# An eight-core convolution and mixture-of-experts kernel: gates by tanh, image 0's tokens between its first steps, the last down projections and mixes carried over an image border

## The chip, the cores and the metric

The kernel runs on all 8 cores of one Trainium2 chip. Each core takes 4 of the 32 images, and no core talks to another. The metric is the device time of the slowest core, in microseconds (us); the median of three runs of the kernel before is 512.67 us.

Engines are called PE (TensorE's matmuls), DVE (VectorE), ACT (ScalarE), POOL (GpSimd) and SP (the engine that only issues DMAs here). Each runs its own instruction stream in order and waits for the others on semaphores.

## The reference, cut to what matters

```python
# L0: convolution 64 -> 64 channels, 3x3, on fake-quantized data
amax = max(|x|) over images, rows and columns, per channel      # over all 32 images
xq   = clip(round(x * 127 / amax)) * amax / 127
wq   = clip(round(w / mean|w|), -1, 1) * mean|w|
y    = conv(xq, wq) + bias
# L1: per image, a token is a pixel with 64 channels
t      = group_norm(y, 32 groups) * gn_scale + gn_bias
probs  = softmax(t @ Wg)                                        # 8 experts
gates  = top 2 of probs, divided by their sum                   # 0 for the others
routed = sum over e of gates[e] * ((silu(t @ w1[e] + b1[e]) * (t @ w3[e] + b3[e])) @ w2[e] + b2[e])
shared = (silu(t @ sw1 + sb1) * (t @ sw3 + sb3)) @ sw2 + sb2
out    = y + routed + shared
```

## The kernel before

**Layout.** Partition (a, c) holds channel c of the rows of parity a, so that 64 channels fill 128 partitions; an image is then 128 x 1568. It is cut in 4 tiles of 392 columns. A **step** is one tile with one of nine experts (the shared one first): 36 steps an image, numbered k = 0 to 35. Steps 0 to 3 are the shared expert on the four tiles; then come tile 0 with its eight routed experts, tile 1, and so on.

**One step.** PE runs 8 up matmuls into PSUM (`up_g`, `up_u`, L1255), ACT makes `s` by Silu (L697), DVE makes `h = (u + b) * s` (`hidden`, L1025), PE runs 4 down matmuls (`down`, L1294), ACT adds a bias and writes one of 12 buffers `ye_sb` (`expert_out`, L709), and four steps behind (`LAG`) the result is **mixed**: times the token's gate, by DVE (`mix`, L1049) or by POOL (`gate`, L542), and then added to `acc` by POOL (L553). From step 14 of image 0 on, the downs of two steps stand together (`batched`, `downs`); before that they come singly. `h` has 4 buffers, `slot` (PSUM) 3, the products of DVE 3.

**Tokens.** The matmuls take each token as two float32r numbers, a high and a low part. `apply` (DVE, L929) normalizes into `xn`, `t_high` (ACT, L623) rounds it into `tok`, and `t_low` (DVE, L939) writes the rest. Ahead of that stand `stats`, `aggregate`, `deviation` (DVE), two small matmuls for group sums (`group_mean`, `group_var`), and `std` (POOL, a power of -0.5, L520).

**Gates.** `route` and `logits` (PE) give the router's logits; `top2` (twelve small DVE operations) finds the two largest; `dl` is their difference. POOL computes `ew = e ** dl` in four parts (`exp`, L526); `gates` (eight DVE operations) makes both weights from it, `gate_rows` (PE) turns them around, ACT copies them to `gT`, SP stores them in `gates_d` (L446) and loads them back, spread over all partitions, one tile at a time in two buffers `gb` (L452).

**Order.** While image p runs its 36 steps, the normalization, tokens and gates of image p+1 are made in between, at steps that constants at the top give (`AT_...`, and `FIRST_...` for image 0). The convolution of image p+2 (`conv`, L1120) stands behind step 35 of images 0 and 1. After step 35 come the downs of steps 34 and 35, each by itself, and the gate rows of the next image between them. DVE mixes the last steps (up to 35, and in image 0 those that it is behind with) before it goes on. `top` and `gn` make a small DVE operation raise a semaphore, and DVE waits for it at once, ahead of whatever comes next:

```python
def top(n, j, ins):
    ins.then_inc(top_link, 1)
    dve.wait_ge(top_link, TOP_LINKS * n + j + 1)
```

Before all this stands a stretch in which 32 images are read for the maxima, and then the convolutions of images 0 and 1.

Of the kernel before, what the change touches and what calls it, by code (L numbers as in the profile page):

```python
# [28 lines left out]
P = 128  # L29
# [36 lines left out]
AT_AGGR, AT_MEAN, AT_DEV, AT_VAR, AT_RSTD, AT_APPLY = 1, 4, 5, 6, 6, (7, 9)  # L66
# [17 lines left out]
EXP_PARTS = 4  # L84
# [61 lines left out]
POOL_STEPS = [k for k in range(STEPS)  # L146
              if k >= TILES and expert_of(k) % 2 == 0 and not AT_EXP <= k + LAG < AT_EXP + EXP_PARTS]
# [8 lines left out]
def on_pool(p, k):  # L156
    return k in POOL_STEPS and not in_tail(p, k) and (p or expert_of(k) == E)

# [42 lines left out]
def conv_moe(nc, x, wT, w13, w2, wg, cb, gns, gnb, b13, b2, group, ident, fold, rev, out):  # L201
    ctx = ExitStack()
    with ctx:
# [29 lines left out]
        e_sb = sb("e_sb", [RB, 2 * BLK])  # L233
# [30 lines left out]
        gmean = sb("gmean", [P, 1])  # L264
# [4 lines left out]
        gain = sb("gain", [P, 1])  # L269
        xn = sb("xn", [P, POS])  # L270
# [14 lines left out]
        den = sb("den", [RB, 2 * BLK])  # L285
# [66 lines left out]
        rstd_done = sem("rstd_done")  # L352
        xn_done = sem("xn_done")
# [25 lines left out]
        N_CONST = 12  # L379
# [26 lines left out]
        def _(sp):  # L406
# [59 lines left out]
            def body(p, par, prep, ahead):  # L466
# [14 lines left out]
                load_gates(p, par, 3)  # L481
                if prep:
                    store_gates(p + 1, 1 - par)
                store(p, 2)
# [15 lines left out]
        def _(pool):  # L500
            pool.memset(half_sb[:], 0.5).then_inc(consts, 1)
            pool.memset(e_sb[:], 2.718281828459045).then_inc(consts, 1)
# [19 lines left out]
            def exp(n, j):  # L522

                part = slice(j * 2 * BLK // EXP_PARTS, (j + 1) * 2 * BLK // EXP_PARTS)
                pool.wait_ge(dl_done, n + 1)
                pool.tensor_tensor(ew[:, part], e_sb[:, part], dl[:, part], ALU.pow).then_inc(ew_done, 1)  # L526

# [3 lines left out]
            for j in range(EXP_PARTS):  # L531
                exp(0, j)
# [23 lines left out]
            def body(p, prep):  # L556
                for k in range(STEPS + LAG):
# [6 lines left out]
                    at_exp = AT_EXP if p else FIRST_EXP  # L564
                    if prep and at_exp <= k < at_exp + EXP_PARTS:
                        exp(p + 1, k - at_exp)
# [5 lines left out]
        def _(act):  # L572
# [20 lines left out]
            def group_mean(n):  # L593
                aux_copy(n, "mean", gmean[:], aux(n, "mean")[:, 0:1])
# [22 lines left out]
            def t_high(n, par, j, a):  # L617
# [4 lines left out]
                act.wait_ge(xn_done, xn_parts(n, (j + 1) * tiles))  # L622
                act.activation(tok[par][a][half, part], xn[half, part], ACT.Identity, bias=gnb_sb[half, 0:1]  # L623
                               ).then_inc(th_done, 1)
# [776 lines left out]
```

## Time and profile before

| | |
|---|---|
| median of 3 runs | 512.67 us (512.29 to 514.17) |
| the profiled execution | 512.1 us, of which 510.6 us lie between its first and last instruction |
| spans of the eight cores | 505.6 to 510.6 us, granted clock 0.984 to 0.995 |
| busy in that span | PE 78%, DVE 70%, ACT 50%, POOL 44% |
| image 0's steps begin | 113.80 us |
| image 1's, 2's, 3's steps begin | 231.14, 329.61, 420.27 us |

All rows are of the slowest core (core 4). Times count from the first instruction. A row of the timeline gives start, duration, engine, line, operation, tiles, shapes and count, and in brackets how long the engine was idle before it and what ended that.

### The profile page before, as it was taken

To read this page: it belongs to the slowest core of one execution; us is meant where nothing else is said; L and a number is where in the kernel's file an instruction comes from. 1 tells how busy PE (TensorE), PEld (TensorE's weight loads), DVE (VectorE), ACT (ScalarE), POOL (GpSimd) and SP (SyncE) were. 2 spreads that over 40 slices of the span, in tenths; PEclk is the share of its full clock that TensorE was granted. 3 is DMA by queue.
4 is the path that set the end of the run, shared out by engine and by line. 5 is a ranking of instruction groups with operands and counts; after the bars stand their busy time and mean duration, and the time that the engine had idled before them with its cause. 6 is when DMAs were issued, how large, how long until landed. Compare 5 with 4: busy or idle time off the path is not lost.

```text
span 510.6 us, 8271 instructions; the slowest of 8 cores (505.6 to 510.6 us)
## 1 busy us (share of the span) xinstructions
PE 399.2 (78%) x2102; PEld 291.7 (57%) x2102; DVE 356.6 (70%) x476; ACT 257.2 (50%) x360; POOL 226.5 (44%) x213
## 2 busy tenths in 40 slices
PE   0000003997999987899999999999999989999994
PEld 0000003995667554678767675876767647777662
DVE  2668968656687688875896878269867785555655
ACT  0010000554585554636786665367766655666663
POOL 6000000040140369682277587703955964276564
PEclk9999999997999999999999999999999999999999
DMA  7899899330003817619205350480062308306410
GB/s 216 286 337 320 284 294 322 129 104 1 1 1 88 174 47 160 142 41 234 83 3 126 84 140 0 112 182 1 1 143 79 65 24 198 72 1 143 124 37 16
DMA packets 12844, 61.46 MB, mean 120 GB/s; under 512 B 2816, under 2 KB 5504, under 8 KB 10624
## 3 DMA queue, kind: packets, MB, share of 16 engines
q1 hardware_dynamic: 10992, 59.01, 42.7%
q10 hardware_dynamic: 1808, 1.93, 1.3%
q8 instruction: 19, 0.31, 0.3%
q14 instruction: 25, 0.20, 0.2%
HBM read 54.91 MB, written 3.61 MB: 115 GB/s over the span
## 4 chain that ended last, share of the span: by engine, by line
PE 50%; DVE 16%; DMA 15%; issue 10%; ACT 4%; POOL 3%; DVEq 1%; SPq 1%; POOLq 0%; ACTq 0%
PE slot L1255 28%; PE ye L1294 14%; DMA amring<-in_x 12%; PE slot L1120 6%; DVE h L1025 4%; DVE amall L771 3%; ACT s L697 2%; DMA amring<-gates_d 2%; POOL acc L553 2%; DVE prod L1049 2%; POOL ew L526 1%; DVE mstage L1025 1%; PE ye L1189 1%; DVE tokb L939 1%; DVE st L895 0%
## 5 line engine op out<-in xcount | busy, mean ns | idle before, releaser
L1255 PE MATMUL slot<-toka,mw 128*128 128x392 f32 x576 | 208.9, 363 | 16.6 <-DVE h L1025 9.4
L1255 PE MATMUL slot<-tokb,mw 128*128 128x392 f32 x576 | 197.6, 343 | 0.0
L697 ACT ACTIVATE s<-slot,b_sb 128x784 f32<-128x784 f32 x144 | 131.4, 914 | 69.5 <-PE slot L1255 68.9
L1025 DVE SCALAR_TENSOR_TENSOR h<-slot,b_sb,s 128x784 f32<-128x784 f32 x108 | 111.5, 1032 | 75.6 <-ACT s L697 65.5
L1255 PEld LDWEIGHTS slot<-toka,mw 128*128 128x128 f32 x576 | 109.2, 190 | 69.1 <-issue 65.9
L553 POOL TENSOR_TENSOR acc<-acc,prod 128x392 f32<-128x392 f32 x80 | 85.3, 1066 | 117.9 <-DVE prod L1049 114.4
L1255 PEld LDWEIGHTS slot<-tokb,mw 128*128 128x128 f32 x576 | 109.8, 191 | 0.0
L1294 PE MATMUL ye<-h,w_sb 128*64 128x392 f32 x432 | 88.4, 513 | 0.9 <-DVE h L1025 0.7
L709 ACT ACTIVATE yes<-ye,b_sb 128x392 f32<-128x392 f32 x108 | 63.2, 587 | 39.0 <-PE ye L1294 35.3
L771 DVE TENSOR_REDUCE amall<-amring 128x1 f32<-128x1568 f32 x28 | 49.5, 1784 | 18.5 <-DMA amring<-in_x 18.0
L553 POOL TENSOR_TENSOR acc<-acc,pprod 128x392 f32<-128x392 f32 x44 | 48.7, 1107 | 9.0 <-POOL pprod L542 9.0
L514 POOL TENSOR_TENSOR mw<-mstage,mw 128x256 fp32r<-128x256 f32 x9 | 6.3, 739 | 91.9 <-ACT mw L671 91.9
L1025 DVE SCALAR_TENSOR_TENSOR mstage<-slot,b_sb,s 128x784 f32<-128x784 f32 x36 | 37.2, 1032 | 13.8 <-ACT s L697 9.7
L1294 PEld LDWEIGHTS ye<-h,w_sb 128*64 128x64 f32 x432 | 24.5, 136 | 33.4 <-issue 33.4
L1049 DVE TENSOR_TENSOR prod<-yes,amring 128x392 f32<-128x392 f32 x60 | 36.2, 613 | 6.4 <-DMA amring<-gates_d 2.7
L1223 PE MATMUL ye<-half_sb 128*128 128x128 f32 x68 | 9.8, 313 | 39.1 <-DVE amall L771 38.9
L1218 PE MATMUL ye<-wsum,half_sb 128*128 128x1 f32 x2 | 0.6, 346 | 45.1 <-DVE wsum L791 45.1
L542 POOL TENSOR_TENSOR pprod<-yes,amring 128x392 f32<-128x392 f32 x32 | 35.3, 1103 | 0.0
L634 ACT ACTIVATE q_own<-qtmp,magic_sb 128x784 fp32r<-128x784 f32 x6 | 5.6, 949 | 55.0 <-DVE qtmp L847 55.0
L1223 PEld LDWEIGHTS ye<-half_sb 128*128 128x128 f32 x68 | 9.5, 227 | 39.4 <-issue 39.4
L709 ACT ACTIVATE mstage<-ye,b_sb 128x392 f32<-128x392 f32 x36 | 21.1, 587 | 20.1 <-PE ye L1294 18.5
L1294 PE MATMUL ye<-mstage,w_sb 128*64 128x392 f32 x144 | 30.6, 503 | 0.8 <-ACT gT L591 0.8
(112 smaller groups left out, 355.9 us busy)
## 6 DMA issues: line engine op xcount, KB each, us to landing
amring<-gates_d SPq DMA_DIRECT2D x32, 784.0 KB, 9.8
amring<-in_x SPq DMA_DIRECT2D x29, 784.0 KB, 8.0
out<-acc SPq DMA_DIRECT2D x16, 196.0 KB, 2.1
xin<-in_x SPq DMA_DIRECT2D x3, 784.0 KB, 7.6
q_oth<-q_own SPq DMA_DIRECT2D x6, 391.5 KB, 5.3
amring<-in_x SPq DMA_DIRECT2D x3, 392.0 KB, 5.7
mstage<-in_w ACTq DMA_DIRECT2D x1, 1152.0 KB, 6.2
amring<-in_x SPq DMA_DIRECT2D x2, 196.0 KB, 5.6
```

What stands on the lines that cost most here:

```text
L514: pool.tensor_tensor(mw[:, e, :, 1, :], mstage[:, e], mw[:, e, :, 0, :].bitcast(F32), ALU.subtract).then_inc(mw_low, 1)
L542: pool.tensor_tensor(pprod[:], ye_sb[k % YE_RING][:], gb[t % 2][:, e - 1, :], ALU.mult).then_inc(mixed_p, 1)
L553: pool.tensor_tensor(acc[t][:], acc[t][:], product(p, k)[:], ALU.add).then_inc(acc_done, 1)
L697: act.activation(s_sb[k % 2][:], g_slot(k)[:, :, 0:TN], ACT.Silu, bias=b13_sb[:, expert_of(k), 0:1]).then_inc(s_done, 1)
L709: act.activation(ye_sb[k % YE_RING][:], ye[k % 2][:, 0:TN], ACT.Identity, bias=b2_sb[:, expert_of(k):expert_of(k) + 1]).then_inc(ye_read, 1)
L771: dve.tensor_reduce(amall[:, 0, i * AM_RING + j + 1:i * AM_RING + j + 2], amring[:, j, :], AX.X, ALU.max, apply_absolute_value=True).then_ ...
L1025: dve.scalar_tensor_tensor(h_sb[k % H_RING][:], u_slot(k)[:, :, 0:TN], b13_sb[:, expert_of(k), 1:2], s_sb[k % 2][:], ALU.add, ALU.mult).th ...
L1049: dve.tensor_tensor(product(p, k)[:], ye_sb[k % YE_RING][:], gb[t % 2][:, e - 1, :], ALU.mult).then_inc(mixed_v, 1)
L1120: ins = pe.matmul(conv_out[t], cw[:, k, hl, dx].rearrange("p a c -> p (a c)"), (q_own, q_oth)[k][n % 2][:, t * TR:(t + 1) * TR, dx:dx + W] ...
L1223: pe.matmul(ye[0][:, 0:P], half_sb[:], half_sb[:], start=True, stop=True)
L1255: ins = pe.matmul(out[:, a, 0:TN], mw[:, expert_of(k), w, part, :], tok[par][a][:, tokens(k)], start=start, stop=not start)
L1294: ins = pe.matmul(ye[k % 2][a * C:(a + 1) * C, 0:TN], w2_sb[:, expert_of(k), :], h_sb[k % H_RING][:, a, :], start=True, stop=True)
```

## The change

- **Gates by tanh.** POOL's four powers an image go. ACT computes `ew = tanh(dl / 2)` in one instruction (`tanh`, after step 24, in image 0 for itself after step 8), and the two weights are (1 - ew)/2 and (1 + ew)/2; the eight operations of `gates` become seven, without the reciprocal.
- **Tokens.** `affine` makes a gain and a shift once (one more 128 x 1 operation); `t_high` reads `x1` with both as scale and bias and no longer waits for `xn`; `t_low` becomes a plain subtraction.
- **Image 0's tokens.** Only tiles 0 and 1 are made ahead of step 0; those of tiles 2 and 3 stand behind steps 0 and 1 on ACT and DVE. The statistics of image 1 move from before step 0 to steps 3 and 4; image 0's routing comes one step later, its gate rows one step sooner (12), image 1's tokens three steps later (11 to 15).
- **Border.** The downs of steps 34 and 35 become a pair at step 1 of the next image; mixes that are late run on DVE in its first steps; the gate rows of an image are made at its own step 0 (before: behind step 34 of the image before). SP stores tile 2 ahead of storing the gates.
- **Who mixes.** POOL takes 16 of an image's 36 mixes (before 14), in image 0 eight (before 4).
- **Waits set later.** `top` goes; each small operation waits for its predecessor just before it runs (`after`).

The core of the diff:

```diff
-AT_HIGH, AT_LOW = (8, 10, 12, 14), (9, 11, 13, 15)
-AT_QUANT, AT_ROUND, AT_ROUTE, AT_LOGITS = (17, 21), (18, 22), 16, 18
-AT_TOP, AT_EXP = (19, 19, 19, 21, 21, 22, 23, 23, 24, 25, 25, 26), 25
-AT_GATES = 30, 31, 31, 31, 32, 33, 33, 33
+AT_HIGH, AT_LOW = (10, 10, 12, 12), (11, 13, 13, 15)
+AT_QUANT, AT_ROUND, AT_ROUTE, AT_LOGITS = (17, 17), (18, 20), 16, 18
+AT_TOP, AT_TANH = (19, 19, 19, 21, 21, 21, 23, 23, 23, 25, 25, 25), 24
+AT_GATES = 27, 27, 27, 29, 29, 29, 31
...
+EARLY_TOKENS = 2
...
-    if batched(p, k):
-        return [m for m in (k - 3, k - 2) if m >= 0] if k % 2 else []
-    return [k - 2] if k >= 2 else []
+    if not batched(p, k):
+        return [(p, k - 2)] if k >= 2 else []
+    if k % 2 == 0:
+        return []
+    return [(p, m) if m >= 0 else (p - 1, m + STEPS) for m in (k - 3, k - 2)]
...
-                pool.tensor_tensor(ew[:, part], e_sb[:, part], dl[:, part], ALU.pow).then_inc(ew_done, 1)
+            def tanh(n):
+                act.wait_ge(dl_done, n + 1)
+                act.activation(ew[:], dl[:], ACT.Tanh, scale=0.5).then_inc(ew_done, 1)
...
+                act.activation(tok[par][a][half, part], x1[par][half, part], ACT.Identity,
+                               scale=gain[half, 0:1], bias=shift_sb[half, 0:1]).then_inc(th_done, 1)
...
+            def affine(n):
+                if n:
+                    dve.wait_ge(th_done, tok_parts(n - 1, TILES, 1))
+                dve.wait_ge(rstd_done, n + 1)
+                gn(n, 1, dve.tensor_tensor(gain[:], rstd[:], gns_sb[:], ALU.mult))
+                dve.scalar_tensor_tensor(shift_sb[:], ngmean[:], gain[:, 0:1], gnb_sb[:], ALU.mult, ALU.add
+                                         ).then_inc(affine_done, 1)
...
+                    for q, j in V_MIXES:
+                        if q == p - 1 and mix_at(q, j) == k + STEPS:
+                            mix(q, 1 - par, j)
...
-                    conv(p + 2, [0])
-                down(p, STEPS - 2, STEPS)
-                if prep:
-                    gate_rows(n)
-                if ahead:
-                    conv(p + 2, [1])
-                down(p, STEPS - 1, STEPS + 1)
-                if ahead:
-                    conv(p + 2, [2, 3])
+                    conv(p + 2, range(TILES))
```

## Rows read from the trace of the kernel before

**Rows 1.** Busy time by stretch: us, then PE, PEld, DVE, ACT, POOL; clock, DMA.
```profile
113.80:130.06 16.26, 12.96 (x58) 9.41 (x57) 9.90 (x16) 8.67 (x13) 0.00 (x0) 0.79 0.01 2
...
167.62:219.70 52.08, 43.60 (x227) 29.68 (x225) 42.19 (x62) 28.44 (x40) 34.62 (x30) 1.00 0.53 121
...
231.14:329.61 98.47, 95.74 (x510) 69.73 (x509) 72.89 (x95) 62.30 (x87) 60.44 (x54) 1.00 0.38 92
329.61:420.27 90.66, 87.07 (x461) 61.21 (x460) 68.05 (x89) 58.96 (x81) 51.21 (x46) 0.99 0.32 73
420.27:510.60 90.33, 83.33 (x434) 59.22 (x432) 50.49 (x64) 54.58 (x73) 47.48 (x47) 0.97 0.36 86
```

**Rows 2.** The chain that ended last: start us, us, what; images 1 and 3.
```profile
325.15 4.62 PE slot L1120 x24
...
420.34 5.83 PE slot L1255 x24
...
443.01 3.07 PE slot L1255 x16
446.09 1.47 PE ye L1294 x8
```

**Rows 3.** Timeline of PE at the start of image 0's steps.
```profile
118.48 0.42 PE L1255 MATMUL slot<-toka,mw 128*128 128x392 f32 x1 [2.20 <-ACT s L697]
...
120.82 0.67 PE L1255 MATMUL slot<-toka,mw 128*128 128x392 f32 x1 [1.09 <-DVE h L1025]
```

**Rows 4.** Busy time in the stretch around them, as in the first group.
```profile
118.00:126.00 8.00, 6.43 (x19) 4.31 (x20) 5.35 (x9) 2.65 (x4) 0.00 (x0) 0.57 0.00 0
```

**Rows 5.** Timeline of ACT there.
```profile
116.78 0.62 ACT L623 ACTIVATE tokb<-xn,gnb_sb 64x392 fp32r<-64x392 f32 x1
117.42 1.72 ACT L697 ACTIVATE s<-slot,b_sb 128x784 f32<-128x784 f32 x2
```

**Rows 6.** Timeline of DVE there.
```profile
117.58 0.62 DVE L939 SCALAR_TENSOR_TENSOR tokb<-xn,gnb_sb,tokb 64x392 fp32r<-64x392 f32 x1
118.23 1.51 DVE L895 BATCH_NORM_STATS2 st<-x 128x6 f32<-128x392 f32 x3
119.65 1.02 DVE L1025 SCALAR_TENSOR_TENSOR h<-slot,b_sb,s 128x784 f32<-128x784 f32 x1
```

**Rows 7.** Timeline of ACT where image 0's gates leave.
```profile
156.28 0.49 ACT L591 ACTIVATE gT<-ye 64x392 f32<-64x392 f32 x1
```

**Rows 8.** Timeline of DVE where they arrive, and later in image 0.
```profile
170.47 1.04 DVE L1049 TENSOR_TENSOR prod<-yes,amring 128x392 f32<-128x392 f32 x2 [2.68 <-DMA amring<-gates_d]
...
172.74 1.02 DVE L1025 SCALAR_TENSOR_TENSOR h<-slot,b_sb,s 128x784 f32<-128x784 f32 x1
...
204.37 0.64 DVE L1049 TENSOR_TENSOR prod<-yes,amring 128x392 f32<-128x392 f32 x1
204.94 1.39 DVE L1049 TENSOR_TENSOR prod<-mstage,amring 128x392 f32<-128x392 f32 x1
```

**Rows 9.** Timeline of POOL beside the last of these.
```profile
204.80 1.10 POOL L553 TENSOR_TENSOR acc<-acc,pprod 128x392 f32<-128x392 f32 x1 [0.20 <-POOL pprod L542]
```

**Rows 10.** Timeline of DVE near the end of image 1's steps.
```profile
308.24 1.03 DVE L1025 SCALAR_TENSOR_TENSOR mstage<-slot,b_sb,s 128x784 f32<-128x784 f32 x1 [0.31 <-DVE den L987]
...
315.57 1.00 DVE L999 CAST gt_hi<-gt 98x256 fp32r<-98x256 f32 x1
```

**Rows 11.** Timeline of PE behind step 35 of image 2.
```profile
419.02 1.32 PE L1294 MATMUL ye<-mstage,w_sb 128*64 128x392 f32 x4 [0.84 <-ACT gT L591]
```

**Rows 12.** Groups of instructions: busy us, mean ns | idle before, releaser.
```profile
L526 POOL TENSOR_TENSOR ew<-e_sb,dl 98x8 f32<-98x8 f32 x16 | 28.0, 1756 | 0.1
...
L542 POOL TENSOR_TENSOR pprod<-yes,amring 128x392 f32<-128x392 f32 x32 | 35.3, 1103 | 0.0
...
L591 ACT ACTIVATE lg<-ye 98x256 f32<-98x256 f32 x4 | 1.5, 384 | 1.5 <-PE ye L1199 1.5
...
L647 ACT ACT_TABLE_LOAD x1 | 1.3, 1283 | 36.2 <-DMA rev_sb<-in_rev 36.2
```

More of the change, by code:

```diff
@@ L156, in on_pool @@
 def on_pool(p, k):
-    return k in POOL_STEPS and not in_tail(p, k) and (p or expert_of(k) == E)
+    return k in POOL_STEPS and not in_tail(p, k) and (p > 0 or expert_of(k) % 4 == 0)
 V_MIXES = [(p, k) for p in range(N_IMG) for k in range(STEPS) if not on_pool(p, k)]
@@ L593, in group_mean @@
             def group_mean(n):
-                aux_copy(n, "mean", gmean[:], aux(n, "mean")[:, 0:1])
+                act.wait_ge(aux_done, aux_use(n, "mean") + 1)
+                act.activation(ngmean[:], aux(n, "mean")[:, 0:1], ACT.Copy, scale=-1.0).then_inc(aux_read, 1)
             def group_var(n):
@@ L716, in body @@
                 if prep and p:
[L718 removed]
+                    act.wait_ge(mixed_v, mix_count(p - 1, TILES - 1))
                     for t in range(TILES):
@@ L722, in body @@
                     silu(p, k)
+                    if p == 0 and k + EARLY_TOKENS < TILES:
+                        for a in range(2):
+                            t_high(0, par, k + EARLY_TOKENS, a)
                     if not batched(p, k):
-                        for m in downs(p, k):
-                            expert_out(p, m)
+                        for q, m in downs(p, k):
+                            expert_out(q, m)
                     if p == 0 and k == FIRST_ROUTE:
@@ L739, in body @@
                         logits(n)
-                    if prep and k in at_high:
-                        t_high(n, npar, at_high.index(k) // 2, at_high.index(k) % 2)
+                    if prep and k == AT_TANH:
+                        tanh(n)
+                    for i in range(2 * NH):
+                        if prep and at_high[i] == k:
+                            t_high(n, npar, i // 2, i % 2)
                     if ahead and k in AT_ROUND:
@@ L1008, in _ @@
             deviation(0)
-            apply(0, 0, 0, first=True)
+            affine(0)
+            apply(0, 0, 0)
+            for a in range(2):
+                t_low(0, 0, 0, a)
             for t in range(1, TILES):
-                apply(0, 0, t, first=True)
+                apply(0, 0, t)
+            for t in range(1, EARLY_TOKENS):
                 for a in range(2):
-                    t_low(0, 0, t - 1, a)
-            for a in range(2):
-                t_low(0, 0, TILES - 1, a)
+                    t_low(0, 0, t, a)
             def hidden(p, k):
@@ L1098, in body @@
                             apply(n, npar, j)
-                    if prep and k in at_low:
-                        t_low(n, npar, at_low.index(k) // 2, at_low.index(k) % 2)
-                    if ahead and k in AT_QUANT:
-                        quant(p + 2, AT_QUANT.index(k))
-                late = [j for q, j in V_MIXES if q == p and mix_at(p, j) >= STEPS]
-                for j in late:
-                    mix(p, par, j)
-                    if in_tail(p, j - 1):
-                        add(p, j - 1)
-                if in_tail(p, STEPS - 1):
+                    for i in range(2 * NH):
+                        if prep and at_low[i] == k:
+                            t_low(n, npar, i // 2, i % 2)
+                    for j in range(XH):
+                        if ahead and AT_QUANT[j] == k:
+                            quant(p + 2, j)
+                if not prep:
+                    late = [j for q, j in V_MIXES if q == p and mix_at(p, j) >= STEPS]
+                    for j in late:
+                        mix(p, par, j)
+                        if in_tail(p, j - 1):
+                            add(p, j - 1)
                     add(p, STEPS - 1)
@@ L1302, in body @@
                     up_u(p, k, par, prep)
-                    for m in downs(p, k):
-                        down(p, m, k)
+                    for q, m in downs(p, k):
+                        down(q, m, (p, k))
                     if p == 0 and k == FIRST_ROUTE:
```

204 lines of the change are left out of this document (106 added, 98 removed).

## The prediction

> **What bounds the kernel now.** I read the stretches first, one for each part of image 0 and then image by image; the reader is to compare PE's busy time with the length [rows 1]. Then the chain that ended last, for what a step costs when nothing is in PE's way: two steps of image 3 take 3.07 us of ups and 1.47 of downs, 4.54 a pair or 2.27 a step, and four tiles of convolution take 4.62 for two [rows 2]. Thirty-six steps are thus 81.7 us. Image 3 is nearly that; images 1 and 2 leave PE idle for 98.47 - 95.74 = 2.73 and 90.66 - 87.07 = 3.59 us; image 0's steps leave it idle for 16.26 - 12.96 = 3.30 at the start and 52.08 - 43.60 = 8.48 from step 18 on [rows 1]. PE sets the end, then, save for holes, and most of the holes lie in image 0.
>
> At the start the timeline of PE names the holes: 2.20 us for ACT's first `s`, 1.09 for DVE's first `h` [rows 3]. ACT writes eight token parts before it gets to `s` at 117.42 [rows 5]; DVE writes its eight low parts, the last at 117.58, and three statistics, before `h` at 119.65 [rows 6]. Behind the holes the granted clock fell: 0.57 over 118 to 126 us, partly at the lower of its two levels (1.2 GHz of 2.4) [rows 4]. From step 17 DVE stands 2.68 us for the gates, copied by ACT at 156.28 and mixed at 170.47, 14.2 later, and `h` of step 18 comes at 172.74 [rows 7, 8]. After that DVE is the slow one: 42.19 busy of 52.08, with small holes like the 0.31 behind `den` [rows 1, 10], and with operations that take long beside POOL's: the same product 0.64 and, beside an add of POOL, 1.39 [rows 8, 9].
>
> **The change, part by part**, against the profiled execution's 512.1 us.
>
> *A, image 0's first four steps.* Four of ACT's parts (0.62 each, issued some 0.65 apart [rows 5]) and four of DVE's go behind the first `s` and `h`, and the three statistics go to steps 3 and 4. ACT is then free 2.6 us earlier; step 0's `s` follows its matmuls at about 115.2, and `h` at 116.1, 3.5 earlier. Behind `h` DVE still owes tile 2 two parts (1.3), so step 2 starts at about 118.3 (before 120.82 [rows 3]); tile 3's parts allow step 3 at 120.5. With its ups, one down and the routing, step 4 can start at 124.7; before, step 4 started at 130.06 (the end of the first stretch [rows 1]) and had the logits (about 0.7) behind it. Like for like this is 4.6 saved. PE's holes shrink from 3.3 to about 1.5 us; if the clock still falls, 2.8 comes back (a mean of 0.57 is 86% of that stretch at the lower level, hence some 5.5 of its 6.43 busy us [rows 4], of which the upper level saves half). Bounds: 1.8 to 6.1 saved. `affine` adds one 128 x 1 operation ahead of the tokens (under 0.3), in the estimate already.
>
> No row shows `t_high` with a scale vector; its nearest row is itself with a bias alone, 0.62 [rows 5], and I add nothing. The Trainium skill, page "ScalarE: Activation LUTs", section "What ACT_TABLE_LOAD costs", states about 93 ns more for each such vector operand. By that the four early parts cost 0.4 us, and the sum below would be 0.4 worse.
>
> *B, on to `h` of step 18.* Image 0's gate rows stand one step sooner (2.4). With A, ACT copies them at about 148.2, and 14.2 later, 162.4, tile 0's gates are there, instead of 170.47. DVE itself has more than a step's 2.27 us in steps 5 to 15 now: three small operations a step (1.5 us), then `apply`, low parts of 1.0 and shared mixes of 0.6 beside `h` of 1.03; added up it is behind by some 2.8 us at step 15, of which PE can bear about 1.6. So DVE reaches the mix at about 162.5, when the gates come. Two products and both `quant` (together 3.3; before, one `quant`) put `h` of step 18 at 166 instead of 172.74: 6.7 earlier, so B is 2.1 beyond A. Bounds: 1 lost (DVE further behind) to 3 saved.
>
> *C, steps 18 to 35 of image 0.* From `h` of step 18 to the last pair of downs it took 219.70 - 172.74 = 46.96 [rows 1, 8]. DVE loses three products (1.8), one `quant` (1.0), some twelve waits of 0.31 (3.7, [rows 10]) and what POOL's four powers of 1.76 us [rows 12] held up (about 2): 8.5 in all. PE's own work is 16 steps of 2.27 and 2.2 until step 20: 38.5, so no more than 8.4 can come. Pairs 20/21, 26/27 and 28/29 still hold 4.7 to 5.3 us of DVE's work against 4.54, and POOL gets four more products of 1.1 [rows 12]. I take 41, 6.0 saved; bounds 2 and 8.4.
>
> *D, images 1 and 2.* Their holes come where DVE does the gates between products, each operation followed by a wait, with some slowed beside POOL (`gt_hi`, a copy of 98 x 256, 1.00 us [rows 10], which ACT does in 0.38 [rows 12]), and in image 2 at its end, where a down waits 0.84 for the copy of the gate rows [rows 11]. The seven operations now stand at steps 27 to 31, the powers are gone, and neither gate rows nor single downs stand at the end. `t_low` and `apply` keep their sizes, so the route of the next image still waits a little. I take 2.0 of 2.73 and 3.0 of 3.59; bounds 0 and all.
>
> *E, image 3's start.* Behind image 2's holes 24 matmuls took 5.83 us [rows 2], at a clock of 0.97 over the image [rows 1]; 24 of the convolution's, of the same shape, take 4.62 at the upper level [rows 2]. With image 2's steps running straight on: 1.2 saved; bounds 0 and 1.2. The moved downs become pairs, 0.15 less at each of three borders: 0.4.
>
> *At no cost.* `tanh` on 98 x 32 lies under ACT's copy of 98 x 256, 0.38 us [rows 12], so under 1.6 for four, on an engine busy 62 of 98 us [rows 1]; without that cover it is 1.6. Late mixes on DVE in the next image's steps 0 to 3 stand where only `h` and two statistics do. POOL loses 28.0 us of powers and gains ten products, 11. SP's store of tile 2 ahead of the gates' waits for POOL's adds, done about three steps earlier. The gates of images 1 to 3 leave later: about 2.1 us after step 0, landing 14.2 later, at 16.3; the first mix is due behind `h` of step 8, at 8 x 2.27 + 2.0 (moved downs and gate rows) + 2.2 = 22.4. That hides them with 6 us to spare.
>
> Sum: 4.6 + 2.1 + 6.0 + 2.0 + 3.0 + 1.2 + 0.4 = 19.3. 512.1 - 19.3 = 492.8; the median stood 0.6 above the profiled execution, so **493**. All upper bounds: 26.4 saved, 486; all lower ones: 3.2, 509.
>
> **The rivals.**
>
> *Image 0 stays bound by DVE*: B and C give nothing, as POOL's added products slow DVE as the powers did. For: 1.39 beside 0.64 [rows 8, 9]. Against: POOL's total falls by 17. 493 + 8 = 501.
>
> *A table load for each tanh.* The trace has one table load, 1.28 us, as Copy, Identity and Silu are all that ACT runs [rows 12]; whether Tanh shares it no row tells. If not, two loads an image: 2.6 x 4 = 10.3 on ACT, with 36 us of slack an image but none within a step. At most 10.3 back: 503. The Trainium skill, "ScalarE: Activation LUTs", same section, gives 2.66 us for a switch with its drain, two an image; by that 21 us return and the time is about 514. The row agrees on the load itself; no switch is in the trace.
>
> *Gates late.* Were they over 6 us later than reckoned, DVE would stand at step 8 of three images; 3 us beyond it make 502. For: the landing shares DMA with stores and other loads. Against: image 0's 14.2 has two tiles' loads issued together.
>
> *Slower: the low clock.* If PE's remaining holes in image 0 keep its clock at the lower level, a step takes up to 2.27 more. This decides from about nine steps on (19.3 / 2.27); held through step 13 it costs 14 x 2.27 = 32, so 525. For: the fall in [rows 4]. Against: there the holes were 2.20 and 1.09 together, and the clock is 1.00 in the later stretch of image 0 [rows 1].
>
> **How the numbers follow.** Forecast 0.68; DVE-bound 0.14; table load 0.06; gates late 0.05; low clock 0.05; nothing happens 0.02. The forecast's own range is 486 to 500. To hold 8 in 10 it must take in the DVE-bound case and part of the two at 502 and 503: 485 to 504. Faster by over 0.5% (2.6 us, about what a measurement tells from no change): 0.68 + 0.14 + 0.05 and two thirds of the table case, 0.91; within it 0.03; slower 0.06.
>
> **What would show each step.** A: `s` of step 0 near 115, no clock well under 1 in 118 to 126, step 4 by 125. B: the first routed product near 162.5, DVE's wait for gates about 0. C: image 0's last downs by 207 and image 1's first ups by 216 (before 231.14). D: images 1 and 2 with under 1 us of idle PE. E: first ups of image 3 at 0.18 us a matmul, as later. Wrong it would be with table loads in the trace, with products waiting for gates at step 8, or with DVE's products beside POOL still near 1.4.

## The result, and the profile after

The changed kernel takes 497.62 us (median of four runs, 496.88 to 498.15) against 512.70 for the kernel before (median of four, 512.29 to 514.17): a ratio of 0.970 (95% interval 0.9676 to 0.9723), 15 us less. Forecast were 493, in a range of 485 to 504. The profiled execution took 497.34 us; its span is 495.8 where before it was 510.6, so 14.8 us are to be found between the two traces.

First the stretches, as in [rows 1], in the trace of the kernel after: from the first ups of image 0 to those of step 4; steps 11 to 17; step 18 to the last pair of downs; images 1, 2 and 3; last, eight microseconds for the clock, which answer to [rows 4]. Columns are the length, the busy time of PE, PEld, DVE, ACT, POOL, then clock and DMA.

```profile
114.92:126.16 11.24, 9.62 (x49) 7.29 (x49) 7.99 (x12) 8.53 (x13) 0.00 (x0) 1.00 0.01 2
...
144.27:168.15 23.88, 20.77 (x103) 14.49 (x101) 17.15 (x26) 14.84 (x20) 0.00 (x0) 0.93 0.55 121
168.15:211.90 43.75, 42.12 (x227) 29.67 (x226) 41.46 (x58) 29.28 (x41) 31.93 (x29) 1.00 0.50 113
...
220.73:317.54 96.81, 94.46 (x510) 70.08 (x509) 71.89 (x94) 63.16 (x88) 55.25 (x51) 1.00 0.39 94
317.54:404.89 87.35, 85.27 (x461) 61.20 (x460) 67.63 (x90) 59.06 (x82) 49.98 (x47) 1.00 0.37 85
404.89:495.80 90.91, 84.02 (x450) 59.11 (x448) 50.34 (x65) 56.48 (x77) 51.59 (x51) 0.99 0.36 84
119.00:127.00 8.00, 7.20 (x37) 5.50 (x38) 5.68 (x8) 5.03 (x8) 0.00 (x0) 1.00 0.01 2
```

The start of image 0 is five microseconds shorter and its clock stays at 1.00. The long part of image 0 from step 18 went from 52.08 to 43.75, with PE busy in 42.12 of it. But the second line is a new loser: 3.11 us of idle PE and a clock of 0.93 in steps 11 to 17. To see what each part gave, the span is cut at the starts of steps (first matmul of the ups), which also puts work that was only moved across a border on both sides of one cut. The right column is an experiment told of below.

| stretch, us | before | after | difference | e5_old_places |
|---|---|---|---|---|
| up to step 0 of image 0 | 113.80 | 114.92 | +1.12 | 114.40 |
| image 0, steps 0 to 3 | 16.26 | 11.24 | -5.02 | 11.27 |
| steps 4 to 10 (logits moved in) | 17.46 | 18.11 | +0.65 | 18.11 |
| steps 11 to 17 | 20.10 | 23.88 | **+3.78** | 20.55 |
| steps 18 to 34 | 48.99 | 40.60 | -8.39 | 40.90 |
| step 35 to step 10 of image 1 | 36.73 | 35.72 | -1.01 | 35.73 |
| image 1, steps 10 to 17 | 20.61 | 22.47 | **+1.86** | 20.51 |
| steps 18 to 34 | 40.85 | 38.65 | -2.20 | 38.65 |
| step 35 to step 10 of image 2 | 37.00 | 35.48 | -1.52 | 35.49 |
| image 2, steps 10 to 17 | 20.53 | 22.17 | **+1.64** | 20.58 |
| steps 18 to 34 | 40.55 | 38.65 | -1.90 | 38.65 |
| step 35 to step 10 of image 3 | 30.06 | 26.24 | -3.82 | 26.25 |
| from there to the end | 67.62 | 67.67 | +0.05 | 67.90 |

The gains add up to 23.9 us (0.65 of it given back by the moved logits), and 7.3 were lost in three stretches of the same kind, those in which the next image's tokens are made; 1.1 is a later start, which differs by some microseconds from core to core in both kernels (109.9 to 114.6 us before, 110.7 to 114.9 after) and is not put down to the change.

What happens there shows in ACT's timeline of the kernel after (start, duration, what; in brackets the idle time before it).

```profile
147.38 1.03 ACT L613 ACTIVATE toka<-x,shift_sb,gain 64x784 fp32r<-64x784 f32 x1
148.44 1.03 ACT L613 ACTIVATE tokb<-x,shift_sb,gain 64x784 fp32r<-64x784 f32 x1
149.50 0.92 ACT L689 ACTIVATE s<-slot,b_sb 128x784 f32<-128x784 f32 x1
...
150.78 0.48 ACT L580 ACTIVATE gT<-ye 64x392 f32<-64x392 f32 x1
151.16 1.03 ACT L613 ACTIVATE toka<-x,shift_sb,gain 64x784 fp32r<-64x784 f32 x1
152.22 1.04 ACT L613 ACTIVATE tokb<-x,shift_sb,gain 64x784 fp32r<-64x784 f32 x1
153.28 0.91 ACT L689 ACTIVATE s<-slot,b_sb 128x784 f32<-128x784 f32 x1
```

Twice two high parts stand in one step, between its `s` and the `s` of the next one. DVE's timeline has the consequence.

```profile
150.59 1.03 DVE L1050 SCALAR_TENSOR_TENSOR h<-slot,b_sb,s 128x784 f32<-128x784 f32 x1 [1.53 <-ACT s L689]
...
154.36 1.03 DVE L1050 SCALAR_TENSOR_TENSOR h<-slot,b_sb,s 128x784 f32<-128x784 f32 x1 [0.67 <-ACT s L689]
...
160.98 0.97 DVE L946 TENSOR_TENSOR tokb<-xn,tokb 64x784 fp32r<-64x784 f32 x1
...
166.99 1.03 DVE L1050 SCALAR_TENSOR_TENSOR h<-slot,b_sb,s 128x784 f32<-128x784 f32 x1 [3.98 <-PE slot L1291]
167.94 1.03 DVE L1074 TENSOR_TENSOR prod<-yes,amring 128x392 f32<-128x392 f32 x2
```

DVE, which has more than a step's work here, stands 1.53 and 0.67 us for `s`; from then on `h`, a shared mix and a low part follow one another without a gap, and the last low part ends at 161.95. The routing needs it, and in PE's timeline (the first line is from step 2 of image 0, the last from image 1) it is the largest hole of all the steps:

```profile
119.80 0.42 PE L1291 MATMUL slot<-toka,mw 128*128 128x392 f32 x1 [1.62 <-DVE tokb L946]
...
154.34 0.42 PE L1291 MATMUL slot<-toka,mw 128*128 128x392 f32 x1 [1.04 <-ACT s L689]
...
162.10 0.42 PE L1225 MATMUL ye<-toka,wg_r 128*128 128x392 f32 x1 [1.80 <-DVE tokb L946]
...
164.10 0.53 PE L1291 MATMUL slot<-toka,mw 128*128 128x392 f32 x1
...
262.45 0.42 PE L1225 MATMUL ye<-toka,wg_r 128*128 128x392 f32 x1 [0.88 <-DVE tokb L946]
```

The matmul at 164.10 takes 0.53 where its like takes 0.34: behind the hole the clock fell. It did so on six of the eight cores. Steps 16 and 17 on two cores of the same execution, first core 0, which kept its clock, then core 6:

```profile
156.40:164.39 7.99, 6.18 (x35) 4.65 (x33) 5.20 (x6) 3.51 (x6) 0.00 (x0) 1.00 1.01 215
```

```profile
158.60:168.15 9.55, 7.75 (x35) 6.18 (x33) 5.48 (x7) 3.52 (x6) 0.00 (x0) 0.82 0.99 215
```

PE is idle for 1.8 us in both; only its busy time differs. The two cores that kept the clock, 0 and 3, took 22.33 us each for steps 11 to 17, the six others 23.84 to 23.88. The same program on one chip thus prices the fall at 1.5 us.

ACT's groups in the kernel after, last, for the operations that no row of before showed:

```profile
L613 ACT ACTIVATE toka<-x,shift_sb,gain 64x784 fp32r<-64x784 f32 x6 | 6.2, 1036 | 0.0
...
L613 ACT ACTIVATE toka<-x,shift_sb,gain 64x392 fp32r<-64x392 f32 x4 | 2.8, 709 | 1.4 <-DVE shift_sb L920 1.4
...
L642 ACT ACT_TABLE_LOAD x1 | 1.3, 1283 | 31.3 <-DMA rev_sb<-in_rev 31.3
L619 ACT ACTIVATE ew<-dl 98x32 f32<-98x32 f32 x4 | 0.9, 228 | 0.8 <-DVE dl L986 0.7
```

There is one table load, as before, and a `tanh` costs 228 ns.

### The profile page after: what moved, and what is told of

Its sections match the earlier page's. It is cut to its first block, busy times and chain, and to the rows that moved or that the text cites. A ratio compares the mean times of both kernels' runs of the same rounds, so it can differ in the third digit from the quotient of the medians.

```text
span 495.8 us, 8254 instructions; the slowest of 8 cores (491.3 to 495.8 us)
## 1 busy us (share of the span) xinstructions
PE 393.0 (79%) x2102; PEld 292.0 (59%) x2102; DVE 347.6 (70%) x466; ACT 260.5 (53%) x364; POOL 208.1 (42%) x206
## 3 DMA queue, kind: packets, MB, share of 16 engines
HBM read 54.91 MB, written 3.61 MB: 118 GB/s over the span
## 4 chain that ended last, share of the span: by engine, by line
PE 69%; DMA 13%; DVE 8%; issue 5%; ACT 4%; POOL 0%; SPq 0%; POOLq 0%; DVEq 0%; ACTq 0%
PE slot L1291 39%; PE ye L1330 18%; DMA amring<-in_x 13%; PE slot L1156 6%; DVE amall L770 3%; PE ye L1259 2%; ACT s L689 2%; PE ye L1225 1%; DVE h L1050 1%; ACT tokb L613 1%; DVE mstage L1050 1%; DVE tokb L946 1%; ACT toka L613 1%; PE ye L1235 1%; DVE prod L1074 0%
## 5 line engine op out<-in xcount | busy, mean ns | idle before, releaser
L1291 PE MATMUL slot<-toka,mw 128*128 128x392 f32 x576 | 206.7, 359 | 7.2 <-DVE h L1050 3.9
L545 POOL TENSOR_TENSOR acc<-acc,prod 128x392 f32<-128x392 f32 x70 | 74.9, 1070 | 141.0 <-DVE prod L1074 139.4
L545 POOL TENSOR_TENSOR acc<-acc,pprod 128x392 f32<-128x392 f32 x54 | 57.9, 1072 | 11.0 <-POOL pprod L534 11.0
L1259 PE MATMUL ye<-half_sb 128*128 128x128 f32 x68 | 10.8, 337 | 40.4 <-DVE amall L770 40.4
L534 POOL TENSOR_TENSOR pprod<-yes,amring 128x392 f32<-128x392 f32 x35 | 37.4, 1069 | 0.0
L1259 PEld LDWEIGHTS ye<-half_sb 128*128 128x128 f32 x68 | 10.6, 252 | 40.5 <-issue 40.5
L1074 DVE TENSOR_TENSOR prod<-yes,amring 128x392 f32<-128x392 f32 x57 | 33.3, 591 | 0.1
```

The costliest lines, as they stand in the source:

```text
L534: pool.tensor_tensor(pprod[:], ye_sb[k % YE_RING][:], gb[t % 2][:, e - 1, :], ALU.mult).then_inc(mixed_p, 1)
L545: pool.tensor_tensor(acc[t][:], acc[t][:], product(p, k)[:], ALU.add).then_inc(acc_done, 1)
L1074: dve.tensor_tensor(product(p, k)[:], ye_sb[k % YE_RING][:], gb[t % 2][:, e - 1, :], ALU.mult).then_inc(mixed_v, 1)
L1259: pe.matmul(ye[0][:, 0:P], half_sb[:], half_sb[:], start=True, stop=True)
L1291: ins = pe.matmul(out[:, a, 0:TN], mw[:, expert_of(k), w, part, :], tok[par][a][:, tokens(k)], start=start, stop=not start)
```

## The experiments

The theory after the result: the loss in steps 11 to 17 comes of where the tokens' parts stand (two of ACT's in one step), and the clock's fall follows from the hole that this makes. Its rival: DVE is simply overloaded by the earlier start of image 0, wherever the parts stand. The other experiments undo one part of the change each, to size the terms of the sum. All ratios are to the kernel before. Stage times are of the slowest core of each profiled execution; e11_again, the changed kernel itself once more, shows how far such readings repeat. The runs were made on more than one chip, and the medians of the kernel before beside them are 513.51 to 513.89, so that a difference of some 1 us between two medians says little. In steps 11 to 17 a core that kept its clock is 1.5 us ahead of one that did not, and a difference between two such cores holds these 1.5.

**e1_spread: one high part a step.**

```diff
-AT_HIGH, AT_LOW = (10, 10, 12, 12), (11, 13, 13, 15)
+AT_HIGH, AT_LOW = (9, 10, 11, 12), (11, 13, 13, 15)
-FIRST_HIGH, FIRST_LOW = (11, 11, 12, 12), (12, 13, 14, 15)
+FIRST_HIGH, FIRST_LOW = (11, 12, 13, 14), (12, 13, 14, 15)
```

> Image 1 to 3's four high token parts go back to one a step (steps 9, 10, 11, 12 instead of 10, 10, 12, 12), image 0's for image 1 to steps 11 to 14 instead of 11, 11, 12, 12. Theory 1 (two of ACT's token writes in one step, 2.1 us, hold up the next Silu, with it h, the low parts behind it and the route): the stretch from step 11 to step 17 gets some 4 us shorter for image 0 and 1.7 each for images 1 and 2, the wait of the route for DVE (1.80, 0.88 us) goes under 0.7, and the clock no longer falls at image 0's route: 490 to 493 us. Rival (DVE has too much to do in those steps, whatever ACT does): the route comes as late as before, 497 to 498.

Measured: 496.03 us, 0.9667 (0.9649 to 0.9684). Image 0 does what the theory says, images 1 and 2 do not. Stretches of e1_spread: steps 11 to 17 of image 0, steps 10 to 17 of images 1 and 2.

```profile
144.07:164.61 20.54, 18.96 (x102) 12.99 (x100) 16.86 (x25) 14.94 (x20) 0.00 (x0) 1.00 0.51 113
...
241.24:264.43 23.19, 20.28 (x107) 14.26 (x105) 18.65 (x20) 16.31 (x22) 16.08 (x15) 1.00 0.22 62
...
338.55:361.42 22.87, 20.25 (x106) 14.21 (x105) 18.06 (x20) 16.31 (x22) 16.07 (x15) 1.00 0.03 10
```

Image 0, where only ACT's high parts were moved, gives back 3.34 of its 3.78 us, with the clock at 1.00 again on all eight cores. The other two images lose 0.7 more each. By the program ACT already writes two copies of `ye` in each odd step of a batched image, and the new places put a high part of 1.04 into steps 9 and 11; that this is the reason is argued, not shown by itself. The next run therefore puts the parts into even steps, one to a step.

**e5_old_places: all of the tokens' places in images 1 and 2 as before the change.**

```diff
-... AT_AFFINE, AT_APPLY = (0, 1, 1, 2), 3, 4, 5, 6, 6, 8, (9, 11)
-AT_HIGH, AT_LOW = (10, 10, 12, 12), (11, 13, 13, 15)
+... AT_AFFINE, AT_APPLY = (0, 1, 1, 2), 3, 4, 5, 6, 6, 7, (7, 9)
+AT_HIGH, AT_LOW = (8, 10, 12, 14), (9, 11, 13, 15)
-FIRST_HIGH, FIRST_LOW = (11, 11, 12, 12), (12, 13, 14, 15)
+FIRST_HIGH, FIRST_LOW = (11, 12, 13, 14), (12, 13, 14, 15)
```

> As e1_spread for image 0, and for images 1 to 3 the gain and shift, the normalization and the high and low token parts at the steps where the kernel before had them (7; 7 and 9; 8, 10, 12, 14; 9, 11, 13, 15), high parts on even steps, low ones on odd steps, one a step. Theory (in images 1 and 2 ACT is full on odd steps, which have two bias copies, so high parts belong on even steps, but one at a time): steps 10 to 18 take 20.6 us in images 1 and 2 (changed kernel 22.5 and 22.2, e1_spread 23.2 and 22.9), image 0 stays as in e1_spread: 490 to 491.5. Rival (the scale vector or the subtraction makes the token work dearer wherever it stands): steps 10 to 18 stay above 22, 494 to 496.

Measured: 490.76 us, 0.9555 (0.9542 to 0.9568), 6.9 less than the changed kernel. Stretches of e5_old_places: steps 11 to 17 of image 0, then images 1 and 2.

```profile
143.78:164.33 20.55, 18.98 (x103) 13.00 (x101) 16.87 (x25) 14.95 (x20) 0.00 (x0) 1.00 0.51 114
...
217.21:312.07 94.86, 94.24 (x510) 70.15 (x510) 71.34 (x94) 63.48 (x88) 55.75 (x51) 1.00 0.39 96
312.07:397.84 85.77, 85.07 (x461) 61.24 (x460) 68.61 (x90) 59.39 (x82) 50.71 (x47) 1.00 0.38 87
```

In the table above every bold difference is gone but for 0.45 us in image 0, 3.33 + 1.96 + 1.59 = 6.9 us, and every other row stays within 0.3 us but for the start. Idle PE in images 1 and 2 is down to 0.6 and 0.7 us. The work of DVE is the same, so the places were the cause. In image 0 they are those of ACT's high parts; in images 1 and 2 the gain and shift, the normalization and the low parts moved as well, and which of these counts was not parted.

**e8_shared_pool: image 0's four shared mixes on POOL.** On top of e5_old_places.

```diff
+    if p == 0 and k < TILES:
+        return True
...
+                if e == 0:
+                    pool.wait_ge(ye_read, k + 1)
+                    pool.tensor_tensor(acc[t][:], ye_sb[k % YE_RING][:], x1[0][:, t * TN:(t + 1) * TN], ALU.add
+                                       ).then_inc(mixed_p, 1)
+                    return
...
```

> e5_old_places with image 0's four shared mixes on POOL, which is idle there, instead of on DVE in steps 12 to 15 beside the low token parts. Theory (what is left of the route's wait in image 0 is DVE's work in those steps): steps 11 to 18 of image 0 get 1 to 2 us shorter than in e5_old_places, 489 to 490.5. Rival (the high parts on ACT in steps 11 to 14 set the low ones): no change against e5_old_places within 0.5 us.

Measured: 490.43 us, 0.955 (0.9536 to 0.9563). Steps 11 to 17 of image 0 in e8_shared_pool:

```profile
144.29:163.75 19.46, 18.72 (x103) 13.05 (x101) 14.99 (x21) 14.94 (x20) 0.78 (x1) 1.00 0.50 110
```

DVE is busy 1.9 us less there, and the stretch is 1.1 shorter. The routing's wait shows the same: first e5_old_places, then e8_shared_pool, each from PE's timeline.

```profile
159.82 0.42 PE L1225 MATMUL ye<-toka,wg_r 128*128 128x392 f32 x1 [1.52 <-DVE tokb L946]
```

```profile
159.25 0.42 PE L1235 MATMUL ye<-toka,wg_r 128*128 128x392 f32 x1 [0.38 <-DVE tokb L956]
```

In the rival's favour, then: 1.1 us are DVE's load. The total differs from e5_old_places by less than the intervals.

**e10_warm: does the clock matter by itself?** 14 matmuls, whose result is overwritten, stand before the routing of image 1.

```diff
+                if n == 1:
+                    for _ in range(14):
+                        pe.matmul(aux(n, "route")[:, 0:P], half_sb[:], half_sb[:], start=True, stop=True)
```

> The changed kernel with 14 small matmuls (128 x 128, result overwritten) ahead of image 0's route, while PE waits there for the low token parts. Theory (the hole of 1.8 us lets the clock fall and this costs 1.5 us more over the route and steps 17 and 18): granted clock 1.00 in steps 16 to 18, the stretch from step 11 to step 18 1.3 to 1.8 us shorter, 495.8 to 496.5. Rival (the fall hides behind DVE, which is late anyway): clock 1.00 but no more than 0.5 us.

Measured: 497.71 us, 0.9691 (0.9677 to 0.9706), no different from the changed kernel, and so not the 495.8 to 496.5 expected. The clock stayed at 1.00 on all eight cores. But the filling ran past the tokens, as PE's timeline of e10_warm shows (two records to a matmul of the filling):

```profile
160.65 3.29 PE L1222 MATMUL ye<-half_sb 128*128 128x128 f32 x28
163.69 0.42 PE L1228 MATMUL ye<-toka,wg_r 128*128 128x392 f32 x1
```

The routing started about 1.1 us later than it could have, and steps 11 to 17 took 23.42 us, against 23.87 in the control (e11_again) on a core whose clock fell and 22.32 on one that kept it: 1.5 gained by the clock less 1.1 of filling. That it was the filling that kept the clock is not shown: in e2_powers PE stands 1.79 to 1.80 us in the same place, unfilled, and no core of the eight fell there.

**e11_again: the changed kernel once more.**

> The changed kernel itself, as a control on this chip: 497 to 498.5, and the ratio to before 0.968 to 0.972.

Measured: 497.47 us, 0.9688 (0.9673 to 0.9702). Steps 11 to 17 took 23.87 on the slowest core. This time cores 2, 5, 6 and 7 kept the clock (22.32 to 22.33 us) and 0, 1, 3 and 4 did not (23.85 to 23.88). Which cores fall is not fixed; the 1.5 us came out the same.

**e2_powers: POOL's four powers an image put back, into an unused tile.** Nothing reads their result.

```diff
+            def power(n, j):
+                part = slice(j * 2 * BLK // 4, (j + 1) * 2 * BLK // 4)
+                pool.wait_ge(dl_done, n + 1)
+                pool.tensor_tensor(spare[:, part], half_sb[0:RB, part], half_sb[0:RB, part], ALU.pow)
...
+                    at_power = 25 if p else 17
+                    if prep and at_power <= k < at_power + 4:
+                        power(p + 1, k - at_power)
```

> The changed kernel with POOL's four powers an image put back at their old steps, their result unused (tanh still makes the gates). Theory (step C: powers hold up DVE's small operations and products in image 0's second half): steps 18 to 35 of image 0 take 2 to 4 us longer and images 1 and 2 some 1 us each: 500 to 503. Rival (the powers lay beside other work, and what shortened image 0 was the order and the waits): 497 to 498.5.

Measured: 500.85 us, 0.9761 (0.9744 to 0.9777). Stretches of e2_powers: steps 18 to 34 of image 0, on the slowest core and on core 4; then images 1 and 2 on the slowest.

```profile
166.75:212.76 46.01, 41.73 (x210) 30.42 (x209) 41.19 (x56) 27.27 (x39) 37.48 (x31) 0.93 0.48 108
```

```profile
166.04:209.95 43.91, 39.25 (x210) 27.86 (x209) 40.89 (x56) 27.77 (x39) 35.52 (x30) 1.00 0.48 108
```

```profile
224.74:321.26 96.52, 94.42 (x510) 69.97 (x509) 72.45 (x94) 63.19 (x88) 62.83 (x55) 1.00 0.40 94
321.26:408.51 87.25, 85.20 (x462) 61.05 (x461) 68.34 (x90) 59.07 (x82) 55.61 (x50) 1.00 0.37 85
```

In image 0 the powers cost 3.0 us on cores 4 and 6, whose clock held (43.9 against 40.9 on the cores of the changed kernel that kept it). On the six others the clock fell in this stretch, and it is 4.0 to 5.2. In images 1 and 2 they cost nothing, though POOL is busy 7.6 and 5.6 us longer there. The median rose by only 3.2, as no core of this run fell in steps 11 to 17 (22.30 to 22.31 us on all eight). What they do is seen in the timelines of the slowest core: DVE's, then POOL's, then PE's.

```profile
197.84 1.38 DVE L1086 TENSOR_TENSOR prod<-yes,amring 128x392 f32<-128x392 f32 x1
200.58 1.41 DVE L1086 TENSOR_TENSOR prod<-mstage,amring 128x392 f32<-128x392 f32 x1 [1.35 <-POOL acc L554]
```

```profile
197.60 1.82 POOL L527 TENSOR_TENSOR spare<-half_sb 98x8 f32<-98x8 f32 x1
199.38 2.18 POOL L554 TENSOR_TENSOR acc<-acc,prod 128x392 f32<-128x392 f32 x2
```

```profile
204.09 0.67 PE L1303 MATMUL slot<-toka,mw 128*128 128x392 f32 x1 [3.23 <-DVE h L1062]
```

POOL's add stands behind the power. DVE has three buffers for its products; the product at 200.58 waits 1.35 us for that add, `h` comes late, and PE stands 3.23 us. The product at 197.84 also takes 1.38 beside a power, but of the nine that ran beside one in this trace seven took 0.55 or 0.56; the mean of all 57 of that kind in the changed kernel is 0.59. The Trainium skill ("SBUF — State Buffer", section "SBUF: two separate sides") says that an operation of DVE with two inputs in SBUF and one of POOL that reads SBUF take the port pair that they share for a whole instruction, and that the one behind stands still meanwhile. The rows agree for one product, though it ends at 199.22 and the power at 199.42; the seven others were not held up, as far as POOL's rough spans can tell.

**e4_at_once: each small operation of DVE waits for its predecessor's end directly behind it, as before.** All places are of the same kind:

```diff
-                    after(n, 0)
+                    dve.wait_ge(top_link, TOP_LINKS * n + 1)
...
-                    after(n, 17)
```

> The changed kernel with DVE's waits behind each small gate operation put back (wait at once, not before the next one). Theory (step C: a dozen waits of 0.31 us in image 0's second half were on the path): steps 18 to 35 of image 0 take 2 to 3.7 us longer, images 1 and 2 under 1 each: 499.5 to 502.5. Rival (they lay beside PE's work): 497 to 498.

Measured: 501.02 us, 0.976 (0.9738 to 0.9783), 3.4 above the changed kernel. Steps 18 to 34 of image 0, and image 1, in e4_at_once:

```profile
166.38:209.37 42.99, 39.19 (x211) 27.83 (x209) 39.45 (x56) 27.17 (x39) 28.12 (x27) 1.00 0.54 119
221.34:319.38 98.04, 94.52 (x510) 70.00 (x510) 72.97 (x94) 63.16 (x88) 55.46 (x51) 1.00 0.40 92
```

In steps 18 to 34 the waits cost 2.1 us in image 0 (against 40.9 on the cores of the changed kernel that kept the clock before; 2.4 against its slowest core), 0.9 to 1.2 in image 1 and 0.4 in image 2; DVE is busy 0.3 and 1.1 us more in the two stretches shown.

**e7_old_mixers: POOL mixes the 14 (in image 0, four) that it did before.**

```diff
-POOL_STEPS = [k for k in range(STEPS) if k >= TILES and expert_of(k) % 2 == 0]
+POOL_STEPS = [k for k in range(STEPS) if k >= TILES and expert_of(k) % 2 == 0 and not 25 <= k + LAG < 29]
...
-    return k in POOL_STEPS and not in_tail(p, k) and (p > 0 or expert_of(k) % 4 == 0)
+    return k in POOL_STEPS and not in_tail(p, k) and (p > 0 or expert_of(k) == E)
```

> The changed kernel with the old share of mixes between DVE and POOL (POOL 4 in image 0 and 14 in the others, instead of 8 and 16). Theory (DVE is the slow engine in image 0's second half, so each product that it does there counts): steps 18 to 35 of image 0 take 1 to 2.4 us longer: 498.7 to 500. Rival (POOL's extra products slow DVE by as much as they take off it): 497 to 498.

Measured: 496.58 us, 0.9668 (0.9655 to 0.9681). Steps 18 to 34 of image 0 in e7_old_mixers:

```profile
169.54:209.56 40.02, 38.94 (x210) 27.97 (x209) 38.52 (x58) 27.16 (x39) 26.27 (x24) 1.00 0.55 124
```

That is better than either expectation. With three instructions more, DVE is busy 0.6 us less (38.52 against 39.14) and the stretch is 0.6 shorter. What a product given to POOL takes from DVE's list, it adds to DVE's other operations while it runs, by these numbers: that part of the change bought nothing.

**e3_ahead: all of image 0's tokens ahead of step 0, with everything else as changed.**

```diff
-EARLY_TOKENS = 2
+EARLY_TOKENS = 4
...
+            for t in range(2, EARLY_TOKENS):
+                for a in range(2):
+                    t_high(0, 0, t, a)
```

> The changed kernel with all four tiles of image 0's tokens made ahead of step 0 again, everything else as changed (the statistics of image 1 stay at steps 3 and 4). Step A is right with 4.3 us: step 4 starts some 3 us later (the statistics' share stays saved), the clock falls again over 118 to 126: 500.5 to 502. Rival (the tokens were never what PE waited for, the statistics were): under 498.5.

Measured: 500.33 us, 0.9746 (0.973 to 0.9763); steps 0 to 3 take 13.86 us, 2.6 more. The stretch that answers to [rows 4], in e3_ahead:

```profile
118.00:126.00 8.00, 5.44 (x21) 3.96 (x19) 4.68 (x7) 4.88 (x7) 0.00 (x0) 0.79 0.00 0
```

PE stands 2.56 us in the ups of step 1, and behind that the clock falls again, on seven of the eight cores; they take 13.59 to 14.15 us for steps 0 to 3, core 6, which kept the clock, 12.61. The places between the steps are worth 2.6 us of the 4.3 saved here, some 1.2 of it through the clock; what the remaining 1.7 come from (the statistics, for one) was not parted.

**e6_border: pairs of downs, late mixes and gate rows at the end of their own image, as before.**

```diff
-    return [(p, m) if m >= 0 else (p - 1, m + STEPS) for m in (k - 3, k - 2)]
+    return [(p, m) for m in (k - 3, k - 2) if m >= 0]
...
+                down(p, STEPS - 2, (p, STEPS))
+                if prep:
+                    gate_rows(n)
...
```

> The changed kernel with the border undone: downs of steps 34 and 35 single, gate rows of the next image between them, late mixes on DVE before the next image, as before the change; gates, tokens and waits as changed. Theory (steps D and E: image 2's end waits there for DVE, ACT and the copy, and image 3 starts at the low clock): image 2's border longer by 2 to 3 us and image 3's start by 1.2, images 0 and 1 under 0.5 each as convolutions cover: 500.5 to 502. Rival (with the gates made at steps 27 to 31 the end of image 2 has nothing left to wait for, so only the single downs cost, 0.15 each): 497.5 to 498.5.

Measured: 500.73 us, 0.9752 (0.9737 to 0.9768), 3.1 above the changed kernel. From step 35 to step 10 of the next image, for images 0 and 2, first in e6_border and then in the changed kernel:

```profile
209.90:246.50 36.60, 36.25 (x197) 27.45 (x196) 24.10 (x32) 19.75 (x30) 16.68 (x16) 1.00 0.51 125
404.77:432.82 28.05, 26.72 (x146) 18.34 (x145) 16.68 (x20) 17.33 (x24) 11.29 (x12) 1.00 0.56 126
```

```profile
208.75:244.47 35.72, 35.72 (x197) 27.71 (x196) 21.78 (x32) 20.09 (x30) 16.83 (x16) 1.00 0.39 97
401.89:428.13 26.24, 26.24 (x145) 18.35 (x145) 15.65 (x20) 17.39 (x24) 10.87 (x12) 1.00 0.61 135
```

PE has no idle time at all in the changed kernel's two stretches. A border without convolutions behind it gains 1.8 us, one with them 0.9. At the former PE stands 0.8 us for ACT's copy of the gate rows in e6_border. The part of the theory on the clock did not come: image 3 starts at 1.00 on all eight cores of e6_border too.

**e9_best: e8_shared_pool with image 0's old mixers.**

```diff
-    return k in POOL_STEPS and not in_tail(p, k) and (p > 0 or expert_of(k) % 4 == 0)
+    return k in POOL_STEPS and not in_tail(p, k) and (p > 0 or expert_of(k) == E)
```

> e8_shared_pool with image 0's routed mixes shared out as before the change (POOL takes expert 8 alone, DVE the rest). If e7_old_mixers was right that POOL's four extra products of image 0 cost some 0.6 us there, this is 489.5 to 490.2; if its gain was the chip's, 490.4 or more.

Measured: 490.21 us, 0.9546 (0.9527 to 0.9565). It beats both kernels, the changed one by 7.4 us, and stands level with e8_shared_pool: 490.21 lies between the two expectations. The stage tells more. Steps 18 to 34 of image 0 take 40.39 to 40.72 us on its eight cores and 40.88 to 41.29 in e8_shared_pool, some 0.4 for the old mixers.

## Why the prediction was right, and where it was wrong

The time fell within the range, on the side and close to the size forecast, but the sum came out 4.5 us too large (19.3 against 14.8), and one step failed. Of the 4.5, step B is 4.1, A 0.3 and the later start 1.1; the rest came out 1.0 better. Part of that is luck, as C and D came right by terms that missed in both directions. The upper bounds add up to 25.4 saved, not to its 26.4; nothing hangs on it.

**A held.** Forecast 4.6 saved, measured 16.26 - 11.24 less 0.7 for the logits that moved: 4.3. `s` of step 0 came 1.1 us after the first ups and `h` 2.4; step 4 started 11.2 after them, forecast 10.9. The clock did not fall on any core; the one hole left is step 2's 1.62.

**B failed.** "B is 2.1 beyond A. Bounds: 1 lost (DVE further behind) to 3 saved." `h` of step 18 came 56.6 us after the start of image 0's steps, before 58.9: 2.3 saved by A and B together, so B lost 2.0, beyond its bound of 1 lost. The step reckoned DVE's load and the gates' landing. The gates were right: the first product at 167.94 waits for none. DVE's load was nearly right: with the parts one to a step and the same work on DVE (e5_old_places) the first product comes 50.0 us after the start of the steps, forecast 48.7, and `h` of step 18 after 53.6, so that B saves 1.0. What the step left out is ACT, whose two parts of 1.03 in one step hold up `s`, and so a DVE that had nothing to spare; nor did it follow the chain to the routing and to the clock. Of the 3.78 lost in steps 11 to 17 the clock is 1.5 (cores of one execution), the rest of what the places cost 1.8 (e1_spread, e5_old_places); a further 1.1 can be had from the shared mixes (e8_shared_pool), which is DVE's load. The places of the tokens cost images 1 and 2 another 3.5.

**C was right in sum, its terms were not.** From `h` of step 18 to the last pair of downs 40.4 us passed, forecast 41. But the powers were put at "about 2" and are worth 3.0, and up to 5.2 where the clock falls with them (e2_powers); the waits were put at 3.7 and are worth 2.1 to 2.4 (e4_at_once), and the products at 1.8 and are worth less than nothing (e7_old_mixers). Single removals of one shared bound need not add up; `quant`'s new place was not tried alone. Its signs, the last downs by 207 and image 1 by 216, were missed (211.90 and 220.73), through B and the later start.

**D was right in sum by luck.** Forecast 5.0 for images 1 and 2, measured 1.66 + 3.31 = 4.97. Steps 18 to 34 gave 4.1 and what lies around the borders 4.4, and the tokens' places took 3.5 back. With the old places the two images give 3.61 + 4.89 = 8.5. The forecast took all its 5.0 from PE's holes, and its sign was under 1 us of idle PE. PE's idle time is 2.35 and 2.08 us, so the holes gave 0.4 and 1.5; the other 3.1 are PE's own busy time, 94.46 and 85.27 where before it was 95.74 and 87.07. How that divides was not parted, but for some 0.5 a border in e6_border's stretches (36.25 against 35.72 and 26.72 against 26.24).

**E was right in that image 3 starts at the upper level**, but its reason is not shown. Before, the clock fell there on four of the eight cores, the slowest one of the profile among them: its first ten steps took 22.5 to 22.7 us on those four and 21.6 on the others, as on all eight of e6_border, where they hold the same work. That is 1.1 saved where 1.2 was forecast, on the cores that fell. As e6_border has the old border and keeps the clock, running straight on over the border was not needed for it; what kept it stays open. The border's moved work was undersized: 0.4 forecast, 0.9 + 0.9 + 1.8 = 3.6 by e6_border's stretches, of which 0.8 is the wait for the copy of the gate rows that D had counted.

**The rivals.** A DVE-bound image 0 did not come: PE is busy 42.12 of 43.75 us from step 18, with DVE close behind at 41.46. There is no table load for `tanh`, so the 503 fell, and with it the 514 by the rule of the Trainium skill ("ScalarE: Activation LUTs", section "What ACT_TABLE_LOAD costs") for a switch; no switch is in any trace here. Gates late: no operation waits for their landing. The low clock came, but elsewhere and small: in steps 16 and 17, for 1.5 us on six of the eight cores, not in the first ones.

**`t_high`'s scale vector** was put at nothing. With scale and bias it takes 709 ns where the old form, with the bias alone, took 619 in the mean (one of them in [rows 5]), and 1036 on 784 columns where the old took 942: 0.09 each. The Trainium skill ("ScalarE: Activation LUTs", section "What ACT_TABLE_LOAD costs") states about 93 ns for each such operand, and the trace agrees with it; four early parts are 0.4 us.

## What to carry to other kernels

When work is moved between the steps of a pipeline, lay out every engine's list for each step, not that of the engine thought to be the bound: here two short operations in one step of an engine busy 62% of the stretch cost 3.3 us in image 0, and moving them apart, with not an instruction less, gave them back; the tokens' places in the next two images cost 3.5 more. A saving that rests on one shared bound should be priced by undoing it alone, since terms that were each wrong made a right sum here. And an extra on a helper engine is to be priced by what it slows: four operations of 98 x 8 cost 3.0 us and more in image 0, where a product of DVE waited for the add behind them, and nothing in images 1 and 2. A stretch in which the clock falls on some cores only has to be compared core by core; the slowest core alone made the powers look like 5 us.

## What the runs showed of the hardware

The same hole of PE, 1.79 to 1.81 us ahead of the routing, is followed by a lower clock on some cores and not on others: on six of eight in the changed kernel's execution, on four of eight in e11_again, on none in e2_powers; nor on any in e10_warm, where it is filled. The fall costs 1.5 us there. On core 6 of e4_at_once it came ahead of that hole and cost nothing (22.67 us for steps 11 to 17, 22.67 to 22.69 on the seven others): the hole shrank to 0.22.

Tanh and Silu run on one table load of 1283 ns. A tensor product of DVE on 128 x 392 takes 0.59 us in the mean; beside a power on POOL it took 0.55 or 0.56 in seven of nine cases, and 1.38 at the most.
